# Routing rows by one product stage, new engine orders, constants moved on GpSimd, rounding adds on GpSimd

**Trace summary.** The page is one execution under the profiler, slowest core; times in us unless marked ns, Lnnn a source line. Parts: engine busy times, 40 slices in busy tenths (PEclk is TensorE's granted clock), DMA queues, the critical chain, the costliest instruction groups (busy, mean ns, idle before and its releaser), DMA issues.

```text
span 267.9 us, 7814 instructions
## 1 busy us (share of the span) xinstructions
PE 228.5 (85%) x3003; PEld 161.0 (60%) x3003; DVE 195.2 (73%) x416; ACT 147.5 (55%) x380; POOL 142.5 (53%) x213
## 2 busy tenths in 40 slices
PE   6787988999989998899987989899999988766453
PEld 3444965777766677577675567577576664453322
DVE  8762586408748458765789599888998999969880
ACT  5534378884885565756662873743668256243010
POOL 8365359289833039014819693308458758254521
PEclk9999799999999999999999999999999999979775
DMA  5501200000000000000000000000000000000000
GB/s 145 137 25 51 79 0 4 0 2 0 2 2 4 2 2 1 2 2 2 2 2 4 0 2 2 2 4 4 0 4 2 12 10 2 10 13 0 11 21 10
DMA packets 7891, 3.91 MB, mean 15 GB/s; under 512 B 2230, under 2 KB 7856, under 8 KB 7856
## 3 DMA queue, kind: packets, MB, share of 16 engines
q1 hardware_dynamic: 6272, 2.63, 3.7%
q10 hardware_dynamic: 1584, 0.79, 1.0%
HBM read 2.89 MB, written 0.52 MB: 13 GB/s over the span
## 4 chain that ended last, share of the span: by engine, by line
PE 53%; DVE 20%; issue 10%; POOL 10%; ACT 6%; POOLq 0%; ACTq 0%; DVEq 0%
PE pair L310 6%; PE pair L373 5%; PE pair L174 4%; PE pair L399 3%; PE pair L387 3%; PE pair L485 3%; DVE pair L1377 2%; PE pair L488 2%; DVE shift_f L1365 2%; PE pair L335 2%; PE pair L421 2%; ACT p_sb L1006 2%; PE pair L308 2%; DVE recx L1384 2%; POOL q_slot L730 2%
## 5 line engine op out<-in xcount | busy, mean ns | idle before, releaser
L1330 DVE TENSOR_REDUCE comb<-pair 128x8 bf16<-128x1024 f32 x32 | 37.8, 1224 | 5.8 <-PE pair L350 5.8
L1006 ACT ACTIVATE p_sb<-pair 128x1024 f32<-128x1024 f32 x32 | 31.9, 1021 | 11.7 <-PE pair L377 11.5
L721 POOL TENSOR_TENSOR q_bf<-q_sb,selT 128x512 bf16<-128x512 f32 x16 | 18.6, 1172 | 7.8 <-ACT selT L837 5.7
L1377 DVE TENSOR_SCALAR pair<-pair 128x1024 f32<-128x1024 f32 x16 | 19.2, 1227 | 4.3 <-PE pair L463 4.3
L1365 DVE TENSOR_REDUCE shift_f<-pair 128x8 f32<-128x1024 f32 x16 | 18.9, 1218 | 2.1 <-PE pair L449 2.0
L174 PE MATMUL pair<-ident 128*128 128x256 bf16 x82 | 14.9, 332 | 6.5 <-POOL ident L646 1.6
L373 PE MATMUL pair<-q_slot,k_sb 32*128 32x256 f32 x256 | 18.3, 399 | 1.7 <-POOL keys_bf L740 0.7
L730 POOL TENSOR_TENSOR q_slot<-q_sb,selT 128x512 f32<-128x512 f32 x16 | 18.2, 1157 | 0.6 <-ACT selT L837 0.6
L1067 ACT ACTIVATE px<-pair 128x1024 f32<-128x1024 f32 x16 | 16.1, 1026 | 4.2 <-PE pair L474 3.9
L387 PE MATMUL pair<-p_sb,v_sb 128*32 128x256 f32 x256 | 17.1, 384 | 1.1 <-ACT p_sb L1006 1.1
L399 PE MATMUL pair<-p_sb,den_rows 128*32 128x128 f32 x512 | 15.6, 274 | 0.3 <-ACT p_sb L1006 0.3
(11 more groups left out here) (260 smaller groups left out, 633.6 us busy)
## 6 DMA issues: line engine op xcount, KB each, us to landing
out_dram<-result SPq DMA_DIRECT2D x8, 64.0 KB, 1.6
wq_load<-in_L_ffn_wq_dram ACTq DMA_DIRECT2D x1, 256.0 KB, 2.9
wk_load<-in_L_ffn_wk_dram ACTq DMA_DIRECT2D x1, 256.0 KB, 4.1
wv_sb<-in_L_ffn_wv_dram ACTq DMA_DIRECT2D x1, 256.0 KB, 4.3
wo_sb<-in_L_ffn_wo_dram SPq DMA_DIRECT2D x16, 16.0 KB
x_sb<-in_x_dram SPq DMA_DIRECT2D x1, 256.0 KB, 4.2
x_sb<-in_x_dram SPq DMA_DIRECT2D x1, 192.0 KB, 3.0
c_sb<-in_ctx_dram SPq DMA_DIRECT2D x1, 192.0 KB, 5.6
```

The lines of the kernel that those rows point to most:

```text
L721: pool.tensor_tensor(q_bf[:, b % 2, slot], q_sb[:, b % 2], selT[:, b, slot, :].unsqueeze(1).to_broadcast([P, G, P]), ALU.mult).then_inc(s[ ...
L1006: act.activation(p_sb[:, 2 * gp + r].rearrange("p k a t -> p (k a t)"), pair_row[home["s", b, gp][r]], ACT.Exp).then_inc(s["exp_s"], 1)
L1330: dve.tensor_reduce(comb[:, b % 2, slot, 2 * r:2 * r + 2, :, 0].rearrange("p i g -> p (i g)"), pair[home["mx", b, slot][r]][:].rearrange(" ...
L1377: dve.tensor_scalar(ps, ps, -CLAMP, CLAMP, ALU.max, ALU.min).then_inc(s["clip_s"], 1)
```

**Old kernel.**

| what | value |
| --- | --- |
| median of three runs | 269.86 us (269.56 to 270.29) |
| profiled execution | 269.67 us, span of its records 267.9 us |
| TensorE busy | 228.5 us, 85% of the span |
| VectorE busy | 195.2 us, 73% |
| ScalarE busy | 147.5 us, 55% |
| GpSimd busy | 142.5 us, 53% |
| mean granted TensorE clock | 0.962 |

**Task.**

```python
x = x + cosine(layernorm(x) @ Wv.T + bv, ctx @ Wt.T + bt)   # every row against every text row
x = x + moe_attention(layernorm(x))   # 4 experts, 16 heads of 8; each row goes to its top 2 of softmax(x @ router_w + b)
x = x + cross_attention(layernorm(x), ctx)                  # 16 heads of 8
x = x + fp4(silu(fp4(n) @ fp4(Wg).T) * (fp4(n) @ fp4(Wu).T)) @ fp4(Wd).T   # n = layernorm(x), width 352
# fp4: blocks of 16, scale = absmax / 6, values rounded to 0, .5, 1, 1.5, 2, 3, 4, 6
```

**Modification.** It drops `front_rows` on TensorE and ScalarE: DVE writes `sel` already spread over an expert's eight columns, and `front_sel` multiplies it with the identity, four products of 32 columns for each of three planes. `front_route` ranks unnormalised probabilities; the normalising moves into a new stage `front_weights` behind it. The subtraction of the row maximum of the logits becomes the bias of ScalarE's Exp, one instruction for each batch. `moe_comb` goes from DVE to ScalarE, the normalisation `n4` of the last LayerNorm too. Batch 0's `x1` is added on DVE. GpSimd's constants are three stages with a semaphore each, and `DVE_ROUNDS` is 8, the number of batches. All five engine orders are new except the DMA queue's; TensorE's has warming products among the last stages.

```diff
-DVE_ROUNDS = 6
+DVE_ROUNDS = 8
...
             def front_sel(b, at):
-                pe.wait_ge(s["picks"], 1)
-                pe.wait_ge(s["rows_s"], FRONT_OF[b] + 1)
+                if b == 0:
+                    pe.wait_ge(s["masks"], 1)
+                pe.wait_ge(s["routed"], FRONT_OF[b] + 1)
                 ps = take("sel", b, at, (s["sel_s"], b + 1))
                 for q in range(3):
-                    last = mm(ps[:, q * P:(q + 1) * P], pick_bf[:, q, :], sel_rows[:, b, :], start=True, stop=True)
+                    for i in range(G):
+                        last = mm(ps[rows_of(i), q * P:(q + 1) * P], sel[:, b, q, :], ident_bf[:], start=q == 0, stop=True,
+                                  skip_group_check=True)
                 last.then_inc(s["sel_ps"], 1)
...
+            cross_out(7, 6); warm(6, 15); tail_n4T(6, 6); warm(7, 4); tail_down(4, 7); tail_gate(6, 0); warm(6, 11)
+            tail_n4T(7, 6); tail_hiddenT(5, 7); warm(7, 3); tail_down(5, 7); tail_gate(7, 0); warm(6, 7)
+            tail_hiddenT(6, 6); warm(6, 3); tail_down(6, 6); warm(6, 16); tail_hiddenT(7, 6); warm(6, 3)
             tail_down(7, 6)
...
-            setup(); setup_late(); front_rstd(0); front_sq(0); front_rn(0); front_rstd(1); weights_up(0)
...
+            setup(); front_rstd(0); setup_spread(); front_sq(0); setup_sums(); front_rstd(1); front_rn(0)
+            weights_up(0); front_rstd2(0); front_sq(1); setup_den(); front_rn(1); weights_back(0); moe_qbf(0, 0)
...
-                act.activation(probs[:, 0:n, :], logits[:, 0:n, :], ACT.Exp).then_inc(s["probs_s"], 1)
+                for k in range(n):
+                    last = act.activation(probs[:, k, :], logits[:, k, :], ACT.Exp, bias=n_max[:, k:k + 1])
+                last.then_inc(s["probs_s"], 1)
...
+            def tail_n4(b):
+                act.wait_ge(s["rstd4"], b + 1)
+                if b >= 1:
+                    act.wait_ge(s["n4q_s"], b)
+                norm_apply(n4[:], x3[:, b, :], 4, b).then_inc(s["n4_s"], 1)
...
                 dve.tensor_tensor(cosine[:, 0:n, :], cosine[:, 0:n, :], dots[:, 0:n, :], ALU.mult).then_inc(s["cos_s"], 1)
+                if g == 0:
+                    dve.wait_ge(s["cos_s"], 1)
+                    dve.tensor_tensor(x1[:, 0:n, :], cosine[:, 0:n, :], x_sb[:, 0:n, :], ALU.add).then_inc(s["x1_s"], 1)
...
+                dve.tensor_tensor(over, by_other, by_self, ALU.is_gt)
+                link(dve.tensor_tensor(ties, by_other, by_self, ALU.is_equal))
+                link(dve.tensor_tensor(ties, ties, earlier[:].unsqueeze(1).to_broadcast([P, n, E, E]), ALU.mult))
+                link(dve.tensor_reduce(rank[:, 0:n], ahead[:, 0:n], AX.X, ALU.add))
+                rows = lambda q: sel[:, lo:lo + n, q].rearrange("p k (e x) -> p k e x", e=E)
+                for q in range(2):
+                    dve.tensor_scalar(rows(q), rank[:, 0:n].unsqueeze(3).to_broadcast([P, n, E, HD]), float(q), None,
+                                      ALU.is_equal)
+                dve.tensor_scalar(rows(2)[:, :, :, 4], rank[:, 0:n], 2.0, -BIG, ALU.is_ge, ALU.mult
+                                  ).then_inc(s["routed"], 1)
```

More of the change, by code:

```diff
@@ L96, in mixed_layers_kernel @@
         e_sum, e_rec, rank = sb("e_sum", [P, F]), sb("e_rec", [P, F]), sb("rank", [P, F, E])
-        over, ties = sb("over", [P, F, E, E]), sb("ties", [P, F, E, E])
+        ahead = sb("ahead", [P, F, E, 2 * E])
         q_sb, k_sb, v_sb = sb("q_sb", [P, 2, G, P]), sb("k_sb", [P, 2, G, P]), sb("v_sb", [P, 2, H, R])
@@ L273, in front_logits @@
                 last.then_inc(s["lg_ps"], 1)
[L275 to L280, removed]
             def front_wrows(g, at):
-                pe.wait_ge(s["routed"], g + 1)
+                pe.wait_ge(s["weighted"], g + 1)
                 ps = take("wrows", g, at, (s["wrows_s"], g + 1))
@@ L404, in moe_spread @@
             def moe_spread(b, at):
+                if b == 0:
+                    pe.wait_ge(s["spread_ready"], 1)
                 pe.wait_ge(s["rw_s"], b + 1)
@@ new lines, in _ @@
+            moe_v(1, 4); front_sel(1, 5); moe_k(1, 0); moe_values(0, 0, 5); moe_scores(0, 1, 1, 3)
+            front_wrows(1, 4); moe_k(2, 5); front_sel(2, 4); moe_q(2, 2); moe_max(1, 0, 0, 3); front_wsel(1, 3)
+            front_sel(3, 4); moe_sums(0, 2); moe_values(0, 1, 6); moe_max(1, 1, 0, 2); front_n1T(2, 7); moe_q(3, 2)
+            moe_v(2, 7); moe_max(2, 0, 0, 1); front_fv(2, 4); moe_mv(1, 7); moe_spread(0, 6); front_dots(2, 7)
+            moe_scores(1, 0, 0, 2); front_nrm(2, 7); moe_max(2, 1, 0, 1); moe_out(0, 6); moe_scores(1, 1, 0, 2)
@@ new lines, in _ @@
+            front_rt(2, 6); moe_k(3, 7); moe_values(1, 0, 4); moe_sums(1, 5); moe_max(3, 0, 0, 1); moe_mv(2, 6)
+            cross_n3T(0, 7); moe_values(1, 1, 4); moe_scores(2, 0, 0, 3); moe_v(3, 5); moe_spread(1, 4)
+            moe_max(3, 1, 0, 1); cross_q(0, 5); setup_ffn(1, 6); moe_values(2, 0, 7); moe_scores(2, 1, 0, 2)
+            moe_mv(3, 7); front_n2T(2, 2); moe_out(1, 6); cross_max(0, 0, 1); front_logits(2, 7)
+            moe_values(2, 1, 4); moe_sums(2, 5); moe_scores(3, 0, 0, 1); moe_q(4, 6); cross_shifts(0, 7)
@@ new lines, in _ @@
+            moe_spread(2, 4); moe_v(4, 5); cross_n3T(1, 6); cross_scores(0, 0, 1); front_sel(4, 6); moe_k(4, 7)
+            cross_shifted(0, 0); moe_q(5, 6); cross_q(1, 7); cross_shifted(0, 1); moe_max(4, 0, 0, 2)
+            moe_values(3, 0, 6); moe_out(2, 2); front_sel(5, 7); moe_max(4, 1, 0, 2); moe_scores(3, 1, 1, 3)
+            moe_k(5, 0); cross_max(1, 1, 2); cross_values(0, 1); moe_max(5, 0, 1, 3); moe_values(3, 1, 0)
+            moe_sums(3, 1); moe_mv(4, 4); front_wrows(2, 5); cross_out(0, 4); cross_kv(2, 1); front_wsel(2, 4)
@@ new lines, in _ @@
+            moe_q(6, 5); cross_n3T(2, 2); moe_spread(3, 3); moe_scores(4, 0, 0, 3); cross_shifts(1, 4)
+            moe_out(3, 5); moe_max(5, 1, 0, 1); moe_scores(4, 1, 2, 3); front_sel(6, 0); moe_k(6, 1)
+            cross_scores(1, 1, 2); moe_values(4, 0, 0); cross_q(2, 1); cross_shifted(1, 0); moe_sums(4, 6)
+            cross_shifted(1, 1); cross_max(2, 0, 1); moe_values(4, 1, 7); moe_mv(5, 6); cross_values(1, 4)
+            cross_kv(3, 7); cross_scores(2, 0, 1); cross_out(1, 6); setup_ffn(2, 7); cross_n3T(3, 4)
@@ new lines, in _ @@
+            cross_shifts(2, 6); moe_spread(4, 5); cross_q(3, 6); tail_n4T(0, 7); cross_shifted(2, 0); moe_out(4, 4)
+            cross_shifted(2, 1); moe_scores(5, 0, 0, 3); cross_values(2, 5); moe_max(6, 0, 0, 1); moe_v(5, 6)
+            cross_out(2, 7); cross_kv(4, 4); tail_gate(0, 3); moe_scores(5, 1, 0, 2); moe_k(7, 2)
+            cross_max(3, 0, 3); moe_q(7, 3); tail_n4T(1, 4); moe_values(5, 0, 5); tail_gate(1, 0)
+            cross_scores(3, 2, 3); moe_sums(5, 2); cross_shifts(3, 3); cross_n3T(4, 0); moe_values(5, 1, 1)
@@ new lines, in _ @@
+            tail_hiddenT(1, 5); tail_n4T(2, 6); moe_spread(6, 7); cross_shifted(4, 0); tail_down(1, 6)
+            tail_gate(2, 2); cross_shifted(4, 1); moe_scores(7, 0, 0, 3); moe_out(6, 2); cross_max(5, 0, 2)
+            cross_values(4, 3); moe_scores(7, 1, 0, 3); moe_values(7, 0, 4); cross_out(4, 5); cross_scores(5, 0, 1)
+            tail_n4T(3, 4); cross_kv(6, 5); cross_shifts(5, 6); moe_values(7, 1, 7); moe_sums(7, 6); tail_gate(3, 2)
+            cross_n3T(6, 7); cross_shifted(5, 0); moe_spread(7, 6); cross_q(6, 7); cross_shifted(5, 1)
@@ new lines, in _ @@
+            tail_hiddenT(2, 4); cross_max(6, 0, 3); moe_out(7, 5); tail_n4T(4, 4); tail_down(2, 2)
+            cross_values(5, 4); cross_scores(6, 0, 1); cross_kv(7, 6); cross_shifts(6, 7); tail_gate(4, 2)
+            cross_n3T(7, 7); cross_shifted(6, 0); cross_out(5, 6); cross_shifted(6, 1); cross_q(7, 7)
+            tail_hiddenT(3, 4); cross_max(7, 0, 3); cross_values(6, 5); cross_scores(7, 0, 1); warm(6, 4)
+            cross_out(6, 6); tail_down(3, 7); cross_shifts(7, 6); warm(6, 4); tail_n4T(5, 6); cross_shifted(7, 0)
@@ L637, in rstd @@
                 last = pool.tensor_tensor(ln_rstd[at], ln_var[at], neg_half[:, 0:hi - lo], ALU.pow)
-                if which < 4:
-                    link(last)
-                    last = pool.tensor_tensor(ln_shift[at], ln_mean[at], ln_rstd[at], ALU.mult)
+                link(last)
+                last = pool.tensor_tensor(ln_shift[at], ln_mean[at], ln_rstd[at], ALU.mult)
                 last.then_inc(s[f"rstd{which}"], 1)
@@ new lines, in _ @@
+            hidden_back(0); cross_k_heads(4); moe_qbf(7, 0); cross_q_heads(4); moe_qbf(7, 1); hidden_up(1)
+            cross_rstd(5); norm_back(2); moe_keys(7); moe_x2b(4); moe_x2b(5); hidden_back(1); moe_qslots(7)
+            tail_rstd(3); cross_k_heads(5); norm_up(3); norm_back(3); cross_q_heads(5); hidden_up(2); cross_rstd(6)
+            tail_rstd(4); hidden_back(2); norm_up(4); cross_k_heads(6); norm_back(4); hidden_up(3); cross_q_heads(6)
+            hidden_back(3); cross_rstd(7); cross_k_heads(7); moe_x2b(6); cross_q_heads(7); tail_rstd(5)
```

(87 more changed lines are left out.)

279 lines of the change are left out of this document (91 added, 188 removed).

**Outcome.** The edit saved 3.0% of the run time.

The changed kernel takes 262.43 us (median of 260.17 to 264.66); the kernel before took 270.08 us in the same series. The ratio is 0.9695, with a 95% interval of 0.961 to 0.978, so the change saves 5.9 to 10.5 us. The profiled execution took 261.93 us, its span is 260.2 us.

The account below looks back on a forecast made before the run. The prediction took TensorE to bound the middle, with only the start and drain able to move: 3 + 2.5 = 5.5 us gained, giving 264.4 us, range 259 to 269.5 us.

Parts of the forecast that it names:

- The dense middle: Between start and drain: TensorE busy 38.05 of 40 us from 160 to 200 us, so new orders count for nothing.
- The start: Before TensorE has steady work: earlier first LayerNorm and shorter batch 0 routing, partly swallowed later, 3 us gained in all.
- moving GpSimd's constants: Start: first LayerNorm put ahead of GpSimd's 4.66 us of constants; about half counted, 2.3 us gained.
- The shorter routing: Start, batch 0: a product, a ScalarE copy and three normalising operations leave the path; 1.5 us gained, an estimate.
- The drain: End of the kernel: warming products and a freer DVE against slower GpSimd rounding adds; net 2.5 us gained.
- The clock: Drain: warming products bring TensorE's granted clock from 0.56 near 1.0; about 1.1 us from 260 us, about as much before.
- about as much before: Drain ahead of 260 us: warming products gain about as much as the 1.1 us counted from 260 us on.
- The rounding: Drain, last batch's hidden block: two GpSimd adds at 926 ns instead of DVE's 526 ns cost 0.8 us more.
- The freer DVE: Drain: DVE loses the last normalisation, 488 ns each, to ScalarE, and gives back an unstated part of the rounding cost.
- The way to the other side: Middle waits 4 us, GpSimd's adds 1.6 us over both last batches, start gains only 2 us: near 273 us; slower, chance 0.13.

**Why the prediction was right in its time and wrong in two of its three terms.**

The forecast was 264.4 us, in a range of 259 to 269.5; 262.43 us was measured. The direction and the size held, but the gain lies elsewhere than the sum put it. That the sum came out is luck in part: it missed a gain of 7.2 us in the middle, and it forecast 2.5 us of gain in the drain where 2.7 us were lost, and these two misses largely cancel.

**Main cause.** The new engine orders carry most of it: they let TensorE idle less in the dense part. With the new orders and the old stages (two-step routing, `comb` and the last normalisation on DVE, DVE's adds for batches 6 and 7) the kernel took 262.9 us against 269.9 before, ratio 0.9755 (0.967 to 0.984), which is 6.6 us; the whole change gave 262.4 us, ratio 0.9695 (0.961 to 0.978), which is 8.2 us. The new stages have a part too: in the new orders, with DVE's adds for batches 6 and 7 kept, they gave 259.5 us, ratio 0.9638 (0.956 to 0.972), about 3 us better than the old stages, though the intervals overlap a little; GpSimd's adds then take some of it back. From the first running maximum to the last `x3` (the rows behind the third layer) it is 203.6 us before, 199.7 with the orders alone and 196.4 with the whole change. From that maximum to the last `x2` (behind the second layer) TensorE's busy time stayed at 165 to 167 us, and its idle time fell from 13.9 us to 9.3 with the orders alone and to 7.2 with the whole change. The first batch reaches `x2` at 71.3 us instead of 95.4, so later layers are there earlier to fill gaps; that this is why the gaps close was only argued. Which of the orders does most was not tried.

**The dense middle (counted as nothing): wrong.** The prediction took one window, 160 to 200 us with 38.05 of 40 us busy, for the whole middle. The window from 120 to 160 us had 35.41, and over the 179 us from the first maximum to the last `x2` the idle time was 13.9 us. From the first maximum to the last `x3` the changed kernel gained 7.2 us (203.6 to 196.4). An engine that is 92% busy over 179 us still has 14 us to give, and the prediction read the fullest window.

**The start (3 us): right in size, its parts not shown.** The first running maximum came 3.2 us earlier, although TensorE's granted clock over the first 36.4 us was 0.81 where it was 0.95 before; the prediction had no term for that, and what it cost was not isolated. Of the two parts, moving GpSimd's constants was put at 2.3 us; with them put back, the first maximum came 1.2 to 2.6 us later than in kernels with the same start, at 264.9 us in all. The direct way is shorter than the prediction had it: the first variance comes 1.9 us earlier, but ScalarE normalises only 0.7 us earlier, behind a weight copy. With the constants put back it normalised 0.95 us later again, and what followed went with a lower granted clock, 0.57 against 1.00 from 17 to 20 us. The shorter routing was put at 1.5 us: with the two-step routing in the new orders the first selector product starts at 33.24 us instead of 31.73 and the first maximum 1.55 us later, of which 0.8 us is a product group that ran at half clock there (1.65 us against 0.83). So the routing itself is worth less than 1.5 us.

**The drain (a gain of 2.5 us): wrong in sign.** From the last `x3` to the last result it went from 22.3 to 25.0 us. Three parts of that term failed.

- The clock (2.2 us gained, half of it from 260 us on): the first half is time that the end waits for. In the kernel before, the chain that ended last holds both groups of products behind the last rounding:

```profile
262.28 0.92 PE pair L516 x3
...
263.86 1.64 PE pair L523 x6
```

  From the first of them to the last result the kernel before took 3.24 us. With warming products this way took 2.34, 2.34 and 2.35 us in the profiles of three variants, at a granted clock of 1.00: 0.9 us of the 1.1 counted. In the profiled execution of the changed kernel it took 3.23 us, as the clock had fallen to 0.53 for the last projection; why it fell there is open. The other half, "about as much before", did not come: without the warming products these groups began 21.7 us behind the last `x3`, with them 21.8, though the granted clock over the drain was 0.68 without and 0.89 with them. The path there leads through GpSimd and DVE, and that half priced time at which TensorE was busy, not time that was waited for.
- The rounding (0.8 us lost): it costs 2.0 us. With DVE's adds put back for batches 6 and 7 and nothing else, the products behind the last rounding began 19.8 us behind the last `x3` instead of 21.8. The whole drain fell by 2.9 us, from 25.0 to 22.1, but 0.9 us of that is the clock just told; the kernel took 259.5 us, with an interval that overlaps the changed kernel's. The single price was right, 930 ns against 526 ns an add; but the prediction's sum counted only the last block. GpSimd works through one list, on single buffers: batch 7 can be normalised only once batch 6's rows are scaled back, its row adds stand behind a hidden block of 2.8 us, and the last hidden block pays again. The last block is scaled 0.9 us later, and from its scaling to its scaling back it takes 1.1 us longer. The way to the other side that the prediction named, 1.6 us over both last batches, was nearer.
- The freer DVE: the prices named make 2.2 - 0.8 = 1.4 us, so the other 1.1 us of the 2.5 rested on the normalisation that DVE loses and on a freer DVE, without a working. No such gain shows: with DVE normalising (new orders, old stages, DVE's adds) the products behind the last rounding began 19.1 us behind the last `x3`, as in the kernel before, and with ScalarE normalising (new stages, DVE's adds) 19.8 us.

So of 7.7 us in the profiles, 3.2 came at the start and 7.2 in the middle and up to the last `x3`, and 2.7 were given back.

**What to carry to other kernels.**

Read the slack of an engine from the whole stretch that it bounds, as length less busy time, before calling a new order worthless; one full window says nothing about its neighbours. In a drain with single buffers, price a move between engines by how often the last batches pass it, not once. A faster clock for an engine is worth only the time for which the end waits on that engine, and only if it is still granted then: compare the last products themselves, not the mean clock of the drain. And one profile of a kernel is one execution; the same instructions ended 0.9 us apart in two of them.

**What the runs showed of the hardware that was not expected.**

A DVE product of four elements a row took 1.47 us. Timelines of DVE and of GpSimd in the changed kernel:

```profile
29.40 1.47 DVE L1329 TENSOR_TENSOR probs<-probs,e_rec 128x4 f32<-128x4 f32 x1
```

```profile
29.36 1.50 POOL L683 TENSOR_TENSOR gu_load<-h_v,h_scale 128x768 f32<-128x768 f32 x1
```

It started 0.04 us after GpSimd's large product and ended with it, at 30.87 and 30.86 us; the same DVE product took 0.16 us, at 27.94 us, in the kernel with the new orders and the old stages. The Trainium skill, "SBUF — State Buffer", section "SBUF: two separate sides", says that DVE and GpSimd share a port pair that one instruction holds whole, and names a DVE operation with two SBUF inputs against a GpSimd one that reads SBUF. This pair of rows agrees with it. Rows just ahead do not, timelines of GpSimd and of DVE again:

```profile
27.77 1.34 POOL L705 TENSOR_TENSOR rnorm<-norm_sq,neg_half 128x6 f32<-128x6 f32 x1 [2.85 <-DVE norm_far L1271]
```

```profile
28.20 0.17 DVE L1313 TENSOR_TENSOR ahead<-ahead,earlier 128x16 f32<-128x16 f32 x1
```

The DVE product has two inputs in SBUF and took 0.17 us in the middle of that GpSimd instruction, by the spans that the profile gives. So in this trace not every GpSimd instruction stops DVE for its whole length.

Warming products do not always bring the clock up. Timeline of TensorE in the changed kernel:

```profile
14.74 2.30 PE L174 MATMUL pair<-ident 128*128 128x256 bf16 x10
...
233.16 1.81 PE L174 MATMUL pair<-ident 128*128 128x256 bf16 x15 [0.39 <-DVE x L1399]
```

Windows of the changed kernel around the first:

```profile
11.00:14.00 3.00, 3.00 (x14) 2.05 (x13) 2.15 (x7) 2.94 (x16) 1.54 (x5) 0.50 0.41 119
14.00:17.00 3.00, 3.00 (x15) 1.87 (x13) 1.23 (x6) 1.55 (x4) 2.77 (x5) 0.52 0.09 25
```

Ten of them took 2.30 us in the start, 230 ns each, and fifteen took 1.81 us in the drain, 121 ns each. From 14 to 17 us the granted clock was 0.52, near the lower level of 1.2 GHz, though TensorE was busy all 3.00 us there and all 3.00 us before; and the product of batch 0's norms, whose input was ready at 15.5 us and which stands behind them and one group of 0.86 us, began at 17.76 us.
